# Gate from the logits with a tanh, function tables loaded by one-column operations, and eight idle products for twelve

**Profile.** One profiled execution on the slowest core, in us unless ns is written; L12 is line 12 of the kernel. 1 busy time (PEld: TensorE's weight loads), 2 busy tenths in 40 slices (PEclk: granted clock), 3 DMA queues, 4 the chain that ended last, 5 costly groups with the idle time before them and its releaser, 6 DMA issues.

```text
span 177.8 us, 3601 instructions; the slowest of 8 cores (171.9 to 177.8 us)
## 1 busy us (share of the span) xinstructions
PE 142.1 (80%) x1176; PEld 92.9 (52%) x1176; DVE 87.9 (49%) x192; ACT 88.4 (50%) x174; POOL 39.3 (22%) x64
## 2 busy tenths in 40 slices
PE   5754899997930999988698078999985889999980
PEld 1532888755920363654462033434333379899970
DVE  1639624436359848754287346677413244222143
ACT  0084428964458446431544129778860276533533
POOL 4063310799602007400501202221100000000000
PEclk9978579999985599999999659999999799999999
DMA  3910000000516999200021630000000000000001
GB/s 125 223 57 0 4 2 0 2 0 4 58 13 67 293 300 420 120 2 0 0 83 56 161 111 29 0 4 0 4 0 0 0 2 4 2 0 4 0 0 30
DMA packets 12346, 9.67 MB, mean 54 GB/s; under 512 B 8689, under 2 KB 11001, under 8 KB 11817
## 3 DMA queue, kind: packets, MB, share of 16 engines
q1 hardware_dynamic: 12185, 9.32, 18.8%
q10 hardware_dynamic: 144, 0.13, 0.2%
HBM read 8.46 MB, written 0.98 MB: 53 GB/s over the span
## 4 chain that ended last, share of the span: by engine, by line
PE 56%; DMA 13%; DVE 10%; ACT 8%; issue 7%; SPq 3%; ACTq 1%; DVEq 0%
PE ps L822 8%; PE ps L803 7%; PE ps L476 6%; PE ps L675 5%; PE ps L687 5%; PE ps L650 3%; PE ps L522 3%; DMA Qs<-q_scratch 3%; PE ps L542 3%; PE ps L518 3%; DMA v_scratch<-vb 3%; DMA Vblk<-v_scratch 2%; DMA wqkvT_sb<-wqkvT 2%; PE ps L538 2%; DMA k_scratch<-U 2%
## 5 line engine op out<-in xcount | busy, mean ns | idle before, releaser
L476 PE MATMUL ps<-idle 128*128 128x512 bf16 x92 | 26.5, 446 | 9.2 <-DMA Vblk<-v_scratch 7.3
L1319 DVE TENSOR_REDUCE neg_max<-ps 128x2 f32<-128x1024 f32 x16 | 19.2, 1222 | 10.2 <-PE ps L650 10.2
L1022 ACT ACTIVATE probs<-ps 128x512 f32<-128x512 f32 x32 | 18.4, 596 | 9.9 <-PE ps L675 9.2
L476 PEld LDWEIGHTS ps<-idle 128*128 128x128 bf16 x92 | 9.8, 110 | 22.2 <-issue 16.0
L1042 ACT ACTIVATE Z<-ps,late_sb 128x256 f32<-128x256 f32 x32 | 13.1, 475 | 10.4 <-PE ps L803 10.3
L822 PE MATMUL ps<-w_sb,Z 128*128 128x128 f32 x128 | 15.6, 276 | 0.5 <-ACT Z L1042 0.5
L822 PEld LDWEIGHTS ps<-w_sb,Z 128*128 128x128 f32 x128 | 15.2, 192 | 1.3 <-issue 0.9
L803 PE MATMUL ps<-M,w_sb 128*128 128x256 f32 x64 | 15.1, 381 | 0.0
L650 PE MATMUL ps<-states,Qs 128*128 128x512 bf16 x32 | 10.3, 410 | 5.3 <-DMA Qs<-q_scratch 4.6
L675 PE MATMUL ps<-Qs,states 128*128 128x256 bf16 x64 | 12.5, 287 | 1.1 <-ACT Qs L1011 0.7
L1413 DVE SCALAR_TENSOR_TENSOR sq<-ps,weight,sq 128x128 f32<-128x128 f32 x16 | 5.5, 350 | 15.5 <-PE ps L822 15.3
(11 more groups left out here) (211 smaller groups left out, 237.9 us busy)
## 6 DMA issues: line engine op xcount, KB each, us to landing
w_sb<-w SPq DMA_DIRECT2D x4, 1024.0 KB, 12.7
Z<-row_of SPq DMA_DIRECT2D x1, 864.0 KB, 16.2
states<-k_scratch SPq DMA_DIRECT2D x3, 288.0 KB
Qs<-q_scratch SPq DMA_DIRECT2D x3, 144.0 KB
k_scratch<-U SPq DMA_DIRECT2D x3, 128.0 KB
xT_sb<-xT SPq DMA_DIRECT2D x1, 256.0 KB, 3.9
x<-x_rows SPq DMA_DIRECT2D x1, 256.0 KB, 5.8
v_scratch<-vb SPq DMA_DIRECT2D x1, 256.0 KB, 5.0
```

The costliest lines, as they stand in the source:

```text
L476: nc.tensor.matmul(ps[:, bank, :], idle[:, 0:P], idle[:], start=True, stop=True)
L1022: nc.scalar.activation(probs[:, g % 2, k, j:j + 2, :].rearrange("p j t -> p (j t)"), ps[:, TILE_BANKS[k % 2], :], ACT.Exp).then_inc(s_prob ...
L1319: nc.vector.tensor_reduce(neg_max[:, p % 2, j * NQ:(j + 1) * NQ], ps[:, 2 * (u % 2):2 * (u % 2) + 2, :], AX, ALU.max, negate=True).then_in ...
```

**Old kernel.**

| | us |
|---|---|
| time, median of 3 runs (lowest to highest) | 181.15 (180.24 to 181.63) |
| time of the profiled execution | 179.35 |
| its span, slowest core (core 6) | 177.8 |
| spans of the 8 cores | 171.9 to 177.8 |
| TensorE busy on core 6 | 142.1 (80%) |
| VectorE busy | 87.9 (49%) |
| ScalarE busy | 88.4 (50%) |
| granted TensorE clock, mean by core | 0.911 to 0.948 |

**Task.**

```python
def moe_ff(x, w_gate, w1, b1, w2, b2):
    B, T, D = x.shape                      # D = 128, hidden 512, 8 experts
    t = x.reshape(B * T, D)
    probs = jax.nn.softmax(t @ w_gate, axis=-1)
    tw, ti = lax.top_k(probs, TOP_K)       # TOP_K = 2
    tw = tw / jnp.sum(tw, axis=-1, keepdims=True)
    out = jnp.zeros_like(t)
    for e in range(N_EXPERTS):
        we = jnp.sum(jnp.where(ti == e, tw, 0.0), axis=-1)
        h = jax.nn.gelu(t @ w1[e] + b1[e]) @ w2[e] + b2[e]
        out = out + we[:, None] * h
    return out.reshape(B, T, D)
...
h = x + attention(layer_norm(x, ln1_w, ln1_b), w_qkv, b_qkv, w_o, b_o)
return h + moe_ff(layer_norm(h, ln2_w, ln2_b), w_gate, w1, b1, w2, b2)
...
x = _layernorm(x + _L0_ffn_ref(x, ...), axis=-1)
```

**Modification.** The logits stay unnormalised. The two largest are found on them directly, by the same comparisons as before with the rank order as the tie-break, and the first one found is taken out by adding -3.0e38 to it. With the gap g between the two, the weights are 0.5 + 0.5 tanh(g/2) and 0.5 - 0.5 tanh(g/2), which equals the softmax renormalised over two. The Exp on ScalarE is replaced by a Tanh, which waits for eight VectorE operations instead of two. A one-column Gelu now stands behind the inverse root and a one-column Sqrt behind the last gelu; their results are used nowhere. The tenth entry of WARM, the idle products ahead of the transposes, goes from 12 to 8. The declarations of the semaphores s_gmax and s_gexp become s_gap and s_tanh.

```diff
+FAR = 3.0e38
...
-        prob, left = sb("prob", [P, NQ, N_EXP]), sb("left", [P, NQ, N_EXP])
+        left = sb("left", [P, NQ, N_EXP])
+        rank, second, gap, table_of = sb("rank", [P, NQ]), sb("second", [P, NQ]), sb("gap", [P, NQ]), sb("table_of", [P, 2])
         hot, key, chosen = sb("hot", [P, NQ, N_EXP]), sb("key", [P, NQ, N_EXP]), sb("chosen", [P, NQ, N_EXP])
-        best, total = sb("best", [P, NQ]), sb("total", [P, NQ])
+        best = sb("best", [P, NQ])
...
-        WARM = (7, 0, 16, 14, 3, 2, 7, 0, 6, 12, 0, 25)
+        WARM = (7, 0, 16, 14, 3, 2, 7, 0, 6, 8, 0, 25)
...
 
                 if x == 1:
-                    pe.wait_ge(s_gmax, 1)
+                    pe.wait_ge(s_gap, 1)
...
 
             act.wait_ge(s_var3, 1)
             inverse_root(rstd3[:], moments3[:, :, 1], 3, eps[:], 1.0, s_std3)
+            nc.scalar.activation(table_of[:, 0:1], eps[:], ACT.Gelu_apprx_tanh)
             act.wait_ge(s_hT_ps, 1)
             nc.scalar.activation(hT[:], ps[:, 7, 0:OWN], ACT.Identity, scale=l("ln2_w"), bias=l("ln2_b")).then_inc(s_hT, 1)
-            act.wait_ge(s_gmax, 1)
-            nc.scalar.activation(prob[:], prob[:], ACT.Exp).then_inc(s_gexp, 1)
+            act.wait_ge(s_gap, 1)
+            nc.scalar.activation(gap[:], gap[:], ACT.Tanh, scale=0.5).then_inc(s_tanh, 1)
             for x in range(N_EXP):
                 if x >= 2:
...
@@ -1044,6 +1047,7 @@
                 if x == BIAS_AT:
                     act.wait_ge(s_wT_ps, 1)
                     nc.scalar.activation(weightT[:], ps[0:N_EXP, DOWN_BANKS[0][0], 0:OWN], ACT.Copy).then_inc(s_wT, 1)
+            nc.scalar.activation(table_of[:, 1:2], eps[:], ACT.Sqrt)
             for q in range(NQ):
                 act.wait_ge(s_var4, q + 1)
                 nc.scalar.activation(rstd4[:, q:q + 1], moments4[:, q, 1:2], ACT.Sqrt, bias=eps[:]).then_inc(s_std4, 1)
...
 
             dve.wait_ge(s_gate, 1)
             logits = ps[:, 6, 0:NQ * N_EXP].rearrange("p (t e) -> p t e", e=N_EXP)
+            first = l("order").unsqueeze(1).to_broadcast([P, NQ, N_EXP])
             then(nc.vector.tensor_reduce(best[:], logits, AX, ALU.max))
-            nc.vector.tensor_tensor(prob[:], logits, wide(best[:]), ALU.subtract).then_inc(s_gmax, 1)
-            dve.wait_ge(s_gexp, 1)
-            then(nc.vector.tensor_reduce(total[:], prob[:], AX, ALU.add))
-            then(nc.vector.reciprocal(total[:], total[:]))
-            then(nc.vector.tensor_tensor(prob[:], prob[:], wide(total[:]), ALU.mult))
-            first = l("order").unsqueeze(1).to_broadcast([P, NQ, N_EXP])
-            for rank in range(2):
-                p = left if rank else prob
-                then(nc.vector.tensor_reduce(best[:], p[:], AX, ALU.max))
-                then(nc.vector.tensor_tensor(key[:], p[:], wide(best[:]), ALU.is_equal))
-                then(nc.vector.tensor_tensor(key[:], key[:], first, ALU.mult))
-                then(nc.vector.tensor_reduce(best[:], key[:], AX, ALU.max))
-                to = chosen if rank else hot
-                then(nc.vector.tensor_tensor(to[:], key[:], wide(best[:]), ALU.is_equal))
-                if rank == 0:
-                    then(nc.vector.scalar_tensor_tensor(out=left[:], in0=hot[:], scalar=-4.0, in1=prob[:],
-                                                        op0=ALU.mult, op1=ALU.add))
-            then(nc.vector.tensor_tensor(hot[:], hot[:], chosen[:], ALU.add))
-            then(nc.vector.tensor_tensor(weight[:], hot[:], prob[:], ALU.mult))
-            then(nc.vector.tensor_reduce(best[:], weight[:], AX, ALU.add))
-            then(nc.vector.reciprocal(best[:], best[:]))
-            nc.vector.tensor_tensor(weight[:], weight[:], wide(best[:]), ALU.mult).then_inc(s_weight, 1)
+            then(nc.vector.tensor_tensor(key[:], logits, wide(best[:]), ALU.is_equal))
+            then(nc.vector.tensor_tensor(key[:], key[:], first, ALU.mult))
+            then(nc.vector.tensor_reduce(rank[:], key[:], AX, ALU.max))
+            then(nc.vector.tensor_tensor(hot[:], key[:], wide(rank[:]), ALU.is_equal))
+            then(nc.vector.scalar_tensor_tensor(out=left[:], in0=hot[:], scalar=-FAR, in1=logits, op0=ALU.mult, op1=ALU.add))
+            then(nc.vector.tensor_reduce(second[:], left[:], AX, ALU.max))
+            nc.vector.tensor_tensor(gap[:], best[:], second[:], ALU.subtract).then_inc(s_gap, 1)
+            then(nc.vector.tensor_tensor(key[:], left[:], wide(second[:]), ALU.is_equal))
+            then(nc.vector.tensor_tensor(key[:], key[:], first, ALU.mult))
+            then(nc.vector.tensor_reduce(rank[:], key[:], AX, ALU.max))
+            then(nc.vector.tensor_tensor(chosen[:], key[:], wide(rank[:]), ALU.is_equal))
+            dve.wait_ge(s_tanh, 1)
+            nc.vector.tensor_scalar(best[:], gap[:], 0.5, 0.5, ALU.mult, ALU.add)
+            then(nc.vector.tensor_scalar(second[:], gap[:], -0.5, 0.5, ALU.mult, ALU.add))
+            nc.vector.tensor_tensor(hot[:], hot[:], wide(best[:]), ALU.mult)
+            then(nc.vector.tensor_tensor(chosen[:], chosen[:], wide(second[:]), ALU.mult))
+            nc.vector.tensor_tensor(weight[:], hot[:], chosen[:], ALU.add).then_inc(s_weight, 1)
```

More of the change, by code:

```diff
@@ L239, in two_layers @@
             s_hbase s_h""")
-        (s_var3, s_std3, s_hn, s_hT_ps, s_hT, s_gate, s_gmax, s_gexp, s_weight, s_wT_ps, s_wT, s_b2_ps, s_accbase, s_bias, s_up, s_gelu,
+        (s_var3, s_std3, s_hn, s_hT_ps, s_hT, s_gate, s_gap, s_tanh, s_weight, s_wT_ps, s_wT, s_b2_ps, s_accbase, s_bias, s_up, s_gelu,
          s_down, s_acc, s_var4, s_std4, s_result, s_out) = sems(
-            """s_var3 s_std3 s_hn s_hT_ps s_hT s_gate s_gmax s_gexp s_weight s_wT_ps s_wT s_b2_ps s_accbase s_bias s_up s_gelu
+            """s_var3 s_std3 s_hn s_hT_ps s_hT s_gate s_gap s_tanh s_weight s_wT_ps s_wT s_b2_ps s_accbase s_bias s_up s_gelu
             s_down s_acc s_var4 s_std4 s_result s_out""")
```

**Estimate beforehand.** The prediction took a handover between engines, idle products delaying hT, as the bound. It summed 0.8 minus 0.4 plus 0.8 to 1.2 us on a lower-clock core, about 0.9 off 181.15 for the slowest: 180.3 us, range 179.0 to 182.0.

**Effect.** New time over old: 0.9951, so close to no change.

Over 17 runs each the kernel took 179.32 us (178.37 to 181.06) where the kernel before took 180.35. The ratio is 0.9951, with a 95% interval of 0.9929 to 0.9973, so about 0.9 us was won. Every ratio here leaves out the executions in a slower state, in which the cores of a die show a lower granted clock than the others, and so it can differ from the ratio of the two medians. The profiled execution took 179.47 us, and its slowest core (core 7) spans 177.9 us.

A forecast was written before the change was run, and what follows sets the result against it.

The forecast's parts named there:

- The square root's load: At the kernel's end: its 1.28 us load moves under the last down products, winning about 0.8 us.
- The gate on the way to the first gelu: From first gate operation to first gelu: eight VectorE steps, about 2.4 us, plus tanh with handovers, 0.3; some 0.4 us longer.
- 0.8 us earlier where the idle products run at the lower clock: Ahead of hT: eight idle products for twelve; gelu's table load limits the gain to 0.8 us, not 1.2.
- The net on those cores: Cores whose products run at full clock: nothing won at the products, net gain 0.2 to 0.5 us.
- The strongest way to the other side: Ahead of the first gelu: tanh not in gelu's table set, two more 1.28 us loads, about 183.0 us; no separate chance given.
- The smaller way to the other side: Ahead of the up products: TensorE idles longer, some core runs them at lower clock, costing about 1 us; no separate chance.
- the sum: Whole kernel: 0.8 minus 0.4 plus 0.8, 1.2 us on a lower-clock core; about 0.9 us for the slowest core.

**Why the prediction was right, and where it missed.**

The forecast was 0.9 us less than 181.15, that is 180.3 us, with a range of 179.0 to 182.0. Measured were 179.32 us and a ratio of 0.9951 (interval 0.9929 to 0.9973), which is 0.9 us less (0.5 to 1.3). The 181.15 was the median of three runs, and over 17 runs the kernel before takes 180.35; so the difference was met, and the time itself lies 1.0 us below the forecast. **The main cause is the early load of the square root's table.** It takes 0.78 us off the last stage (last addition to last normalised half), 2.57 to 1.79, on every core in every profiled execution that has it. Added alone to the kernel before it gave a ratio of 0.9914; taken out of the changed kernel, it left 1.0034. Everything else in the change, taken together, costs a little.

- *The square root's load, 0.8 us.* Right in size and reason: the load stood between the first half's variance and its root, and the second half's statistics hid 0.5 of its 1.28 us. With the early load taken out of the changed kernel, the variance ends at 173.65, the load runs from 173.72 to 175.00 and the root starts at 175.02. The Trainium skill (ScalarE: Activation LUTs, "What ACT_TABLE_LOAD costs") puts a switch at about 2.66 us, a load of 1283 ns and a drain of 1380 ns. The trace has the 1.28 us of load, and no room for a drain ahead of it or behind it.
- *The gate on the way to the first gelu, 0.4 us longer.* Right in sign, too large: 2.26 us became 2.50, so 0.24. Eight steps of VectorE ahead of the tanh were put at 2.4 us, and took 2.39. The tanh with its handovers was put at 0.3 us more, but the first gelu starts 0.11 us after the tanh starts. That is the term that was too large.
- *hT (the scaled transposes that the gate and the experts read) 0.8 us earlier where the idle products run at the lower clock, no change elsewhere.* From the output product to hT it was 5.03 and 5.27 us on such cores, and with eight products it is 4.33 to 4.85: 0.2 to 0.9 us won, and 0.42 on the slowest cores of the two profiled executions (5.27 to 4.85). Where the idle products run at full clock hT comes 0.17 us later (4.16 to 4.33), as gelu's load and its one-column operation now end after the transposes; the forecast had nothing for this. The net on those cores was forecast as 0.2 to 0.5 us won. Two of the eight won it (38.72 to 38.30 us from the output product to the end of the last half, 0.42), and the other six lost 0.3 to 2.0 us, for the reason below.
- *The tables of tanh and gelu.* The strongest way to the other side, two more loads, didn't come: no load stands between gelu's own and the first gelu, tanh between them included.
- *The smaller way to the other side came true, and was weighed too lightly.* This is the step that missed: the sum had no term for it. Behind the eight products TensorE has little to do until hT is there (on one core 0.57 us in the 1.93 us before it), the granted clock can fall to 0.50 (1.2 GHz), and the first sixteen up products then take 5.12 to 6.71 us instead of 3.70. It was forecast for "some core" at 1 us. It hit 7 of the 16 cores profiled, and cost 0.7 to 2.4 us there (38.99 to 40.66 us, against 38.30 on the cores that kept the full clock throughout). Six of the seven are cores whose idle products had run at full clock, so fewer products mostly gave time to some cores and took it from others. In the kernel before, with eight products instead of twelve as the only change, the ratio was 0.9993. With twelve products in the changed kernel no core had the fall. With eight and then four more during the wait for hT none had it either, and the stretch took 38.30 us on such a core where it had taken 40.56. The Trainium skill (TensorE: Matmul & The Clock Gate, "What's actually happening") says that the throttled clock is the default and activity releases it; the traces agree in that the 0.50 came behind the light stretch and not where four products filled it.

So the sum came out for partly wrong reasons: 0.78 of it is the term forecast at 0.8. The rest was forecast at about 0.1 for the slowest core, and it is larger than that on single cores, with either sign. On the slowest cores of the two profiled executions the stretch from the output product went only from 39.82 to 39.52 us, where the sum for such a core said 1.2 us less: 0.42 was won ahead of hT and 0.78 at the end, 0.97 was lost between hT and the first down product (5.38 to 6.35), and 0.07 came back behind it. That the whole met 0.9 us is in part luck.

What stays open: what decides which core's clock falls, as two cores of the changed kernel with the same light stretch kept it at 1.00; and why the early square root alone gave a larger gain in time (at least 1.0 us by its interval, from 7 runs) than the 0.78 us that its trace shows.

**What to carry to other kernels.**

Look for a table load that stands between the last reduction and the last normalisation of a kernel, and issue a one-column operation of that function as soon as the previous function has done its last work. Here the load (1.28 us) and the operation (0.20 us) ran under the last down products and delayed nothing. Ahead of an operation that is itself on the path, do this only where the wait there is longer than the load: gelu's early load moved hT 0.17 us back on the cores whose idle products ran at full clock. Before idle products are cut, look not only at what they delay but also at the idle stretch that they leave in front of the next heavy products. Moved into the wait, four of them kept the clock up on all eight cores; what that is worth in the kernel's time is not shown.

**What was not expected of the hardware.**

Five cores of the changed kernel in one execution had the same instructions and the same waits, 4.33 or 4.34 us from the output product to hT, and TensorE equally light ahead of it. Three ran the sixteen up products in 5.12, 5.38 and 6.54 us, and two in 3.70. With 1.03 us of idle products in the wait, all five cores of this kind ran them in 3.70. And the fall comes late: on the slowest of these cores the microsecond with TensorE 0.06 busy (135 to 136) was still granted 1.00, the fall came at about 137.2, and the 0.50 lay on the busy stretch from 138 on. So the light stretch and the stretch that pays for it are different rows of the profile.
